# One attention kernel, one slot table: the maxima steps, the output and the maxima rows of each batch get other places

## The chip, the cores and the metric

The kernel runs on one core of a Trainium2 chip. The metric is the time of the whole program on the device in microseconds (us), as the median of several runs. A profile comes from one execution more, taken by the hardware profiler. In it PE is TensorE, PEld its weight loads, DVE VectorE, ACT ScalarE, POOL GpSimd, and SP SyncE, which issues the DMAs.

## What is computed

A block of three layers on x (32 batches, 64 queries, 128 features): cross attention to a context of 1601 keys with 16 heads of 8 features, then a self attention without a softmax, then a mixture of 8 experts. The change touches only the cross attention:

```
q = split_heads(layernorm(x) @ Wq.T + bq)
k = split_heads(ctx @ Wk.T + bk)
v = split_heads(ctx @ Wv.T + bv)
scores = einsum('bhqd,bhkd->bhqk', q, k) / sqrt(8)
scores = where(mask, scores, 1e-9)          # the mask is all ones
attn = softmax(scores, axis=-1)
x = x + (merge_heads(attn @ v) @ Wo.T + bo)
```

## The kernel before

**A batch in tiles.** The 1601 keys of a batch are 13 tiles (KT) of 128 keys, the last of 65. A tile's scores of all heads come from 16 matmuls into one PSUM tile `score` (L771), ScalarE takes the exponential of it into `probs` (L571), and 16 matmuls multiply by V and add into `pvps` (L788). The softmax needs each query's maximum ahead of the scores. It is found in 16 steps per batch: a step (L753) is four matmuls of K and queries into one of the two PSUM tiles `maxps`, and a VectorE reduction (L605) of them. A step may begin when the reduction of the step two before it is done. When all 16 are done, `split_m` on VectorE (L614, L619, L621, L624, L626) takes the maximum over the chunks and splits it into three bf16 parts, four matmuls turn these into rows (`m_rows`, L761), ScalarE copies them to `mrows` (L552), and a DMA (L402) writes them into rows of the queries, so that the score matmuls subtract the maximum. The first scores of a batch wait for that DMA (`m_in`).

**Other work of a batch.** K is projected in four pieces (`k_proj`, L731), each copied by ScalarE (L544) and split by GpSimd into three bf16 parts in four instructions (L490, L492, L493, L495), then written to DRAM and read back into `kst`. V is projected in four pieces (`v_proj`, L738), three of eight matmuls and a last one of two, each copied by VectorE (L635). At the end VectorE copies `pvps` to `oT` (L642, tile 0 of the next batch), TensorE transposes it (`o_back`, L796), and VectorE normalizes (`norm_o`, L648 and L652). K, V, the maxima rows and the transposed output share one PSUM bank, `misc`. So each of these items waits on TensorE until the item before it has been copied out (`evacuated(pe, *misc_before(pos))`); behind an output that is the wait for `att_done`, which the second instruction of L652 gives.

**The order.** It is written out by hand. All engines walk over positions `pos` from FIRST to LAST, one for each tile of the 32 batches (TILES = 416) with some ahead and behind. `MISC` and `MAX_AT` give, as offsets to the batch's tile 0, at which position an item or a step of a batch stands. Modulo 13 every position is one of 13 slots, and a round of 13 slots holds the scores of one batch, the maxima of the next, V of the next two and K of the next three. At each position TensorE issues the scores of tile pos, P·V of tile pos − 1, then the item of `misc` (`other`), then the steps (`maxima`). VectorE issues, if it is their position, `split_m` (slot 8), the copy of `pvps` (slot 0), the V copy, the reductions of the steps, and last the normalization. The slots before:

```
slot   item      steps        slot   item       steps
0      K 0       5            7      -          15
1      -         6, 7         8      K 3        -   (split_m)
2      V 2       -            9      max. rows  0, 1 of the next batch
3      V 3       8, 9         10     V 1        -
4      K 1       10           11     output     2, 3
5      V 0       11, 12       12     -          4
6      K 2       13, 14
```

V 3 is the short piece.

Of the kernel before, what the change touches and what calls it, by code (L numbers as in the profile page):

```python
# [61 lines left out]
class QueryPhase:  # L62
# [154 lines left out]
    def all_true(self, eng):  # L217
# [2 lines left out]


MISC = {-39: ("k", 0), -35: ("k", 1), -33: ("k", 2), -31: ("k", 3), -21: ("v", 0), -16: ("v", 1), -11: ("v", 2),
        -10: ("v", 3), -4: ("m", 0), 24: ("o", 0)}
MAX_AT = {-17: (0, 1), -15: (2, 3), -14: (4,), -13: (5,), -12: (6, 7), -10: (8, 9), -9: (10,), -8: (11, 12),
          -7: (13, 14), -6: (15,)}
SPLIT_M = -5
LOADS = {-48: "ctx", -28: "k_write", -26: "k_read", -4: "m_rows"}
FIRST = -26
TILES = NB * KT
LAST = TILES + 12  # L230
PRIMED = (("k", 0), ("k", 1), ("k", 2), ("k", 3), ("v", 0), ("v", 1))


def batch_at(pos, off):

    b = (pos - off) // KT
    return b if (pos - off) % KT == 0 and 0 <= b < NB else None


def misc_at(pos):  # L240

    for off, (kind, n) in MISC.items():
        b = batch_at(pos, off)
        if b is not None and not (b == 0 and (kind, n) in PRIMED):
            return kind, b, n
    return None


def maxima_at(pos):

    return [(batch_at(pos, off), step) for off, steps in MAX_AT.items() if batch_at(pos, off) is not None
            for step in steps]


def misc_before(pos):

    for back in range(pos - 1, FIRST - 1, -1):
        if misc_at(back):
            return misc_at(back)
    return "v", 0, 1  # L260


def cross_attention(nc, keep, drams, w, late_in):
# [6 lines left out]
    with ExitStack() as ctx:  # L270
# [12 lines left out]
        v = [sb(f"v{i}", [P, KT, NPAIR, VW], F32) for i in range(2)]  # L283
# [47 lines left out]
        def evacuated(eng, kind, b, n):  # L331

            if kind == "v":
                eng.wait_ge(v_evac, b * 4 + (n + 1))
            elif kind == "k":
                eng.wait_ge(k_evac, b * 4 + (n + 1))
            elif kind == "m":
                eng.wait_ge(mrow_evac, b + 1)
            else:
                eng.wait_ge(att_done, b * 2 + 2)  # L340
# [13 lines left out]
        def queries_of(b):  # L354

            return qc[:, :, b * SQ:(b + 1) * SQ]

        def keys_in(eng, b):

            for part in kst_in:  # L360
                eng.wait_ge(part, b * 48 + 48)

        def sync_program(sp):
# [40 lines left out]
            def later():  # L404

                query.store_q(sp, False)
                load_qc(False)
                for name, shape, to_all in LATE_WEIGHTS:
                    src = drams[name].to_broadcast([P, shape[1]]) if to_all else drams[name]
                    sp.dma_start(w[name][:, :], src).then_inc(late_in, 16)  # L410
# [15 lines left out]
            with sp.If(query.all_true(sp)):  # L426
                later()
                for pos in range(FIRST, LAST):
                    for off, what in LOADS.items():
# [43 lines left out]
        def pool_program(pool):  # L473
# [35 lines left out]
            with pool.If(query.all_true(pool)):  # L509
                for pos in range(FIRST, LAST):  # L510
                    item = misc_at(pos)
# [22 lines left out]
        def scalar_program(act):  # L534
# [27 lines left out]
            with act.If(query.all_true(act)):  # L562
                def exponentials(tile):

                    if not 0 <= tile < TILES:
                        return
                    n = keys_of(tile % KT)
                    act.wait_ge(score_ready, tile + 1)
                    if tile >= NPR:
                        act.wait_ge(pv_done, tile - NPR + 1)  # L570
                    nc.scalar.activation(probs[tile % NPR][0:n, :],  # L571
                                         score[0:n, :, :].rearrange("k a c -> k (a c)"), ACT.Exp).then_inc(exp_done, 1)

                for pos in range(FIRST, LAST):
                    exponentials(pos)
# [24 lines left out]
        def vector_program(dve):  # L600
# [65 lines left out]
            with dve.If(query.all_true(dve)):  # L666
                for pos in range(FIRST, LAST):
                    b = batch_at(pos, SPLIT_M)
# [57 lines left out]
        def tensor_program(pe):  # L726
            def k_proj(b, rb, j, buf, bank=misc):
                lo, hi = CH[j]
                if j == 0:
                    pe.wait_ge(ctx_in[buf], rb * 16 + 16)  # L730
                nc.tensor.matmul(bank[:, 0:hi - lo], wk[:, :], ctxT[buf][:, lo:hi], start=True, stop=True)\  # L731
                    .then_inc(k_done, 1)

            def v_proj(b, g, buf):
                t0, t1 = VG[g]
                for t in range(t0, t1):
                    n = keys_of(t)
                    last = nc.tensor.matmul(misc[0:n, (t - t0) * P:(t - t0 + 1) * P],  # L738
                                            ctxT[buf][:, t * P:t * P + n], wv[:, :], start=True, stop=True)
                last.then_inc(v_done, 1)  # L740

            def max_step(b, s, buf, queries, first):
                chunk, quad = s // 4, s % 4
                if not (first and s < 2):
                    pe.wait_ge(max_red, b * 16 + (s - 1))
                    if not isinstance(b, int):
                        pe.sem_inc(max_begun, 1)
                lo, w = MCH[chunk]
                for a in range(2):
                    rows = slice(64 * a, 64 * a + 64)  # L750
                    for side in range(2):
                        pair = 2 * quad + side
                        last = nc.tensor.matmul(maxps[s % 2][64 * side:64 * side + 64, a, 0:w], queries[rows, pair, :],  # L753
                                                kst[buf][rows, pair, lo:lo + w], start=True, stop=True)
                last.then_inc(max_ready, 1)

            def m_rows(b):

                pe.wait_ge(m_parts, b + 1)
                for quad in range(4):  # L760
                    last = nc.tensor.matmul(misc[0:2 * M_PARTS, quad * P:(quad + 1) * P], mparts[:, quad, :],  # L761
                                            ident_b[:, :], start=True, stop=True)
                last.then_inc(mrow_done, 1)
# [29 lines left out]
            def o_back(b):  # L793
                pe.wait_ge(oT_copied, b + 1)
                for r in range(2):
                    last = nc.tensor.transpose(misc[:, r * P:(r + 1) * P], oT[:, r * P:(r + 1) * P], ident[:, :])  # L796
                last.then_inc(oT_back, 1)
# [13 lines left out]
            with pe.If(query.all_true(pe)):  # L811
                def maxima(pos):

                    for b, s in maxima_at(pos):
                        if s == 0:
                            pe.wait_ge(q_in, NSLOT * 16 if (b + 1) * SQ <= 512 else 2 * NSLOT * 16)
                            keys_in(pe, b)
                        max_step(b, s, b % NB3, queries_of(b), b == 0)

                def other(pos):  # L820

                    item = misc_at(pos)
                    if not item:
                        return
                    kind, b, n = item
                    evacuated(pe, *misc_before(pos))
                    if kind == "k":
                        k_proj(b, b // NB3, n, b % NB3)
                    elif kind == "v":
                        v_proj(b, n, b % NB3)  # L830
                    elif kind == "o":
                        o_back(b)
                    else:
                        m_rows(b)

                def score_tile(tile):

                    if 0 <= tile < TILES:
                        b, t = divmod(tile, KT)
                        if t == 0:  # L840
                            pe.wait_ge(m_in, b * 16 + 16)
                        if tile >= 1:
                            pe.wait_ge(exp_done, tile)
                        scores(b, t, b % NB3, queries_of(b))

                def value_tile(tile):

                    if 0 <= tile < TILES:
                        b, t = divmod(tile, KT)
                        p_v(b, t, b % 2, tile % NPR, b == 0)  # L850

                pe.wait_ge(cst, 2)
                for pos in range(FIRST, LAST):
                    score_tile(pos)
                    value_tile(pos - 1)
                    other(pos)
                    maxima(pos)
            with pe.Else():
                def body(b, r, half, known):
                    prev = ("v", 0, 1) if known == 0 else ("o", b - 1, 0)  # L860
# [55 lines left out]
        @block.tensor  # L916
        def _(pe):
            tensor_program(pe)
# [613 lines left out]
```

## Time and profile before

| | us |
|---|---|
| median of 3 runs | 1267.99 |
| lowest and highest | 1264.76, 1268.93 |
| profiled execution, its own time | 1265.53 |
| its span, first to last instruction | 1263.6 |
| TensorE busy in the span | 1101.9 (87%) |
| VectorE busy | 821.3 (65%) |
| ScalarE busy | 637.0 (50%) |
| GpSimd busy | 525.4 (42%) |

The attention's scores run from 124 to 912 us; ahead of them lie the queries and the first batch's K, V and maxima, behind them the two other layers. Busy shares of the whole span are a mean over these stages. The mean granted TensorE clock over the span is 0.938 of full speed.

### The profile page before, as it was taken

The page shows a single profiled execution, that of the slowest core. Times are in us where ns is not written, and L with a number is a line of the kernel's source. Part 1 is how long each engine was busy: PE and PEld are TensorE (multiplying, and loading weights), DVE is VectorE, ACT ScalarE, POOL GpSimd, SP SyncE. Part 2 cuts the span into 40 slices and gives each one's busy share as a digit, 9 for nine tenths or more (in the row PEclk, how much of TensorE's full clock was granted, in tenths as well). Part 3 has the DMA queues.
Part 4 walks back from the last instruction along what each step waited for, and adds up shares of the span by engine and source line. Part 5 has one row for each costly group of instructions (what it writes and reads, how often), then busy time and mean ns, then how long its engine had stood idle before and what let it go on. Part 6 is the DMA issues. An engine that isn't in the chain of part 4 may idle for free. (4 is left out here: it accounts for less than half of the span.)

```text
span 1263.6 us, 41424 instructions
## 1 busy us (share of the span) xinstructions
PE 1101.9 (87%) x18314; PEld 701.5 (56%) x18314; DVE 821.3 (65%) x1431; ACT 637.0 (50%) x767; POOL 525.4 (42%) x631
## 2 busy tenths in 40 slices
PE   2515999999999999999999999998674789999996
PEld 1203555555556555555655555555453657777775
DVE  7625778878787878777877878788168871111115
ACT  1301666666666666666666666665634133333331
POOL 6265556455545555554555455560078120000001
PEclk7656999999999999999999999999977879999999
DMA  6465565565556655665565566552010000000001
GB/s 223 143 206 193 167 193 170 187 186 171 186 183 199 192 178 182 180 189 184 174 186 182 185 190 191 164 162 74 4 35 0 1 1 17 18 17 17 17 17 33
DMA packets 62865, 164.24 MB, mean 130 GB/s; under 512 B 7904, under 2 KB 18784, under 8 KB 62560
## 3 DMA queue, kind: packets, MB, share of 16 engines
q1 hardware_dynamic: 62688, 161.64, 40.9%
q8 instruction: 141, 2.31, 0.8%
q14 instruction: 36, 0.29, 0.1%
HBM read 117.88 MB, written 43.54 MB: 128 GB/s over the span
## 5 line engine op out<-in xcount | busy, mean ns | idle before, releaser
L605 DVE TENSOR_REDUCE mx<-maxps 128x2 f32<-128x802 f32 (+1 forms) x512 | 485.9, 987 | 114.4 <-PE maxps L753 110.5
L571 ACT ACTIVATE probs<-score 128x1024 f32<-128x1024 f32 (+1 forms) x416 | 425.8, 1024 | 242.2 <-PE score L771 239.6
L788 PE MATMUL pvps<-probs,v 128*17 128x128 f32 x6656 | 263.6, 275 | 2.1 <-issue 1.3
L490 POOL CAST kparts<-kf 128x400 bf16<-128x400 f32 (+1 forms) x128 | 67.1, 524 | 341.5 <-ACT kf L544 285.7
L771 PEld LDWEIGHTS score<-qc,kst 64*128 64x128 bf16 x6656 | 123.1, 96 | 134.5 <-ACT probs L571 83.3
L771 PE MATMUL score<-qc,kst 64*128 64x64 bf16 x6656 | 171.4, 192 | 27.4 <-ACT probs L571 27.2
L753 PE MATMUL maxps<-kst,qc 64*64 64x401 bf16 (+1 forms) x2048 | 162.2, 355 | 14.5 <-DMA kst<-k_scr 7.7
L788 PEld LDWEIGHTS pvps<-probs,v 128*17 128x17 f32 x6656 | 146.4, 96 | 24.0 <-issue 3.2
L731 PE MATMUL misc<-ctxT,wk 128*128 128x400 f32 (+1 forms) x252 | 125.5, 581 | 32.3 <-ACT kf L544 19.8
L1403 DVE SCALAR_TENSOR_TENSOR acc<-ps_dn,swe,acc 128x128 f32<-128x128 f32 x128 | 36.0, 344 | 171.9 <-PE ps_dn L1441 154.3
L1337 ACT ACTIVATE hT<-ps_up 128x512 f32<-128x512 f32 x128 | 76.0, 598 | 139.1 <-PE ps_up L1452 139.0
L738 PE MATMUL misc<-wv,ctxT 128*128 128x128 f32 (+1 forms) x832 | 128.3, 294 | 8.6 <-ACT kf L544 6.5
L544 ACT ACTIVATE kf<-misc,bk 128x400 f32<-128x400 f32 (+1 forms) x126 | 75.0, 595 | 109.1 <-PE misc L731 72.0
L635 DVE COPY v<-misc 128x512 f32<-128x512 f32 (+1 forms) x128 | 75.6, 590 | 80.6 <-PE misc L738 80.6
L1441 PEld LDWEIGHTS ps_dn<-wdn,hT 128*128 128x128 f32 x1024 | 119.2, 192 | 14.8 <-issue 14.8
L495 POOL TENSOR_TENSOR kparts<-krest,kparts 128x400 bf16<-128x400 f32 (+1 forms) x128 | 119.7, 935 | 10.0
L492 POOL TENSOR_TENSOR krest<-kf,kparts 128x400 f32<-128x400 f32 (+1 forms) x128 | 119.4, 933 | 10.3
L738 PEld LDWEIGHTS misc<-wv,ctxT 128*128 128x128 f32 (+1 forms) x832 | 102.1, 191 | 36.8 <-issue 19.7
L493 POOL TENSOR_TENSOR kparts<-kf,kparts 128x400 bf16<-128x400 f32 (+1 forms) x128 | 120.4, 940 | 0.0
L1452 PE MATMUL ps_up<-xn3T,wup 128*128 128x512 f32 x256 | 118.3, 606 | 1.2 <-PEq L928 0.9
L1441 PE MATMUL ps_dn<-wdn,hT 128*128 128x128 f32 x1024 | 119.3, 275 | 0.0
L753 PEld LDWEIGHTS maxps<-kst,qc 64*64 64x64 bf16 x2048 | 48.1, 105 | 126.8 <-issue 62.2
(159 smaller groups left out, 699.0 us busy)
## 6 DMA issues: line engine op xcount, KB each, us to landing
kst<-k_scr SPq DMA_DIRECT2D x192, 400.2 KB, 4.2
k_scr<-kparts SPq DMA_DIRECT2D x32, 1200.8 KB, 4.9
ctxT<-in_ctxT SPq DMA_DIRECT2D x32, 800.5 KB, 7.0
kst<-in_mask SPq DMA_DIRECT2D x1, 3202.0 KB, 13.5
q_scr<-kst SPq DMA_DIRECT2D x6, 384.0 KB, 4.5
qc<-q_scr SPq DMA_DIRECT2D x6, 384.0 KB, 6.7
wup<-in_w_up SPq DMA_DIRECT2D x8, 256.0 KB, 2.7
wdn<-in_w_dn SPq DMA_DIRECT2D x8, 256.0 KB, 3.1
```

Source lines behind the costliest of these rows:

```text
L492: nc.gpsimd.tensor_tensor(krest[:, 0:w], f, part(HI), ALU.subtract).then_inc(k_chain, 1)
L493: nc.gpsimd.tensor_tensor(part(MID), f, part(HI), ALU.subtract).then_inc(k_chain, 1)
L495: nc.gpsimd.tensor_tensor(part(LO), krest[:, 0:w], part(MID), ALU.subtract).then_inc(k_split, 1)
L571: nc.scalar.activation(probs[tile % NPR][0:n, :], score[0:n, :, :].rearrange("k a c -> k (a c)"), ACT.Exp).then_inc(exp_done, 1)
L605: nc.vector.tensor_reduce(mx2[:, chunk, 2 * quad:2 * quad + 2], maxps[s % 2][:, :, 0:MCH[chunk][1]], AX.X, ALU.max).then_inc(max_red, 1)
L731: nc.tensor.matmul(bank[:, 0:hi - lo], wk[:, :], ctxT[buf][:, lo:hi], start=True, stop=True)\
L738: last = nc.tensor.matmul(misc[0:n, (t - t0) * P:(t - t0 + 1) * P], ctxT[buf][:, t * P:t * P + n], wv[:, :], start=True, stop=True)
L753: last = nc.tensor.matmul(maxps[s % 2][64 * side:64 * side + 64, a, 0:w], queries[rows, pair, :], kst[buf][rows, pair, lo:lo + w], start=T ...
L771: last = nc.tensor.matmul(score[0:n, a, pair * SQ:(pair + 1) * SQ], kst[buf][rows, pair, t * P:t * P + n], queries[rows, pair, :], start=T ...
L788: last = nc.tensor.matmul(pvps[32 * g:32 * g + VW, r * P:(r + 1) * P], v[p][0:n, t, pair, :], moving[:, pair, :, :], start=(t == 0 and r = ...
L1441: last = nc.tensor.matmul(ps_dn[tb % 2][:, j * P:(j + 1) * P], hT[tb % 2][:, c, j * P:(j + 1) * P], wdn[p][:, c, :], start=(c == 0), stop= ...
L1452: nc.tensor.matmul(ps_up[c][:, :], wup[p][:, c * P:(c + 1) * P], xn3T[:, 512 * tb:512 * tb + 512], start=True, stop=True).then_inc(up_done, 1)
```

## The change

Only the table and the order within one slot change. The steps of a batch are dealt anew: step 8 moves to slot 2 (beside V 2), slot 3 has 9 and 10, slot 4 has 11, slot 5 has 12, slot 6 has 13, slot 7 has 14 and 15; the others stay. The output item moves from slot 11 to slot 12, where step 4 is; on VectorE the normalization then comes behind the reduction of step 4. In slot 9 TensorE issues steps 0 and 1 of the next batch ahead of the maxima rows. LAST grows by one, since the last output is one position later.

```diff
--- before.py
+++ after.py
@@ -220,14 +220,14 @@
 
 
 MISC = {-39: ("k", 0), -35: ("k", 1), -33: ("k", 2), -31: ("k", 3), -21: ("v", 0), -16: ("v", 1), -11: ("v", 2),
-        -10: ("v", 3), -4: ("m", 0), 24: ("o", 0)}
-MAX_AT = {-17: (0, 1), -15: (2, 3), -14: (4,), -13: (5,), -12: (6, 7), -10: (8, 9), -9: (10,), -8: (11, 12),
-          -7: (13, 14), -6: (15,)}
+        -10: ("v", 3), -4: ("m", 0), 25: ("o", 0)}
+MAX_AT = {-17: (0, 1), -15: (2, 3), -14: (4,), -13: (5,), -12: (6, 7), -11: (8,), -10: (9, 10), -9: (11,),
+          -8: (12,), -7: (13,), -6: (14, 15)}
 SPLIT_M = -5
 LOADS = {-48: "ctx", -28: "k_write", -26: "k_read", -4: "m_rows"}
 FIRST = -26
 TILES = NB * KT
-LAST = TILES + 12
+LAST = TILES + 13
 PRIMED = (("k", 0), ("k", 1), ("k", 2), ("k", 3), ("v", 0), ("v", 1))
 
 
@@ -853,8 +853,13 @@
                 for pos in range(FIRST, LAST):
                     score_tile(pos)
                     value_tile(pos - 1)
-                    other(pos)
-                    maxima(pos)
+                    item = misc_at(pos)
+                    if item and item[0] == "m":
+                        maxima(pos)
+                        other(pos)
+                    else:
+                        other(pos)
+                        maxima(pos)
             with pe.Else():
                 def body(b, r, half, known):
                     prev = ("v", 0, 1) if known == 0 else ("o", b - 1, 0)
```

## Rows read from the trace of the kernel before

**Rows 1.** Windows view, attention: busy us of each engine, granted clock, DMA share, GB/s:

```profile
300.00:500.00 200.00, 193.78 (x4164) 117.09 (x4162) 159.34 (x233) 128.86 (x145) 105.13 (x128) 1.00 0.59 184
```

**Rows 2.** Timeline, slots 10 to 1, steady (start us, length us, engine, line, operation):

```profile
517.92 0.41 PE L771 MATMUL score<-qc,kst 64*128 64x64 bf16 x16
...
519.91 0.41 PE L771 MATMUL score<-qc,kst 64*128 64x64 bf16 x16
...
520.81 0.44 PE L796 MATMUL misc<-ident,oT 128*128 128x128 f32 x2
...
521.18 0.53 PE L753 MATMUL maxps<-kst,qc 64*64 64x400 bf16 x8
521.59 1.89 DVE L605 TENSOR_REDUCE mx<-maxps 128x2 f32<-128x800 f32 x2 [0.89 <-PE maxps L753]
...
521.64 0.45 PE L771 MATMUL score<-qc,kst 64*65 64x64 bf16 x16
...
523.30 0.41 PE L771 MATMUL score<-qc,kst 64*128 64x64 bf16 x16 [0.29 <-ACT probs L571]
...
523.63 0.47 DVE L652 TENSOR_TENSOR att<-misc,rec 64x64 f32<-64x64 f32 x2
...
524.20 0.94 PE L731 MATMUL misc<-ctxT,wk 128*128 128x400 f32 x2
...
525.07 0.36 PE L753 MATMUL maxps<-kst,qc 64*64 64x400 bf16 x4
...
525.36 0.41 PE L771 MATMUL score<-qc,kst 64*128 64x64 bf16 x16
```

**Rows 3.** Timeline, slots 6 to 9 of the round before, with GpSimd splits:

```profile
510.32 0.41 PE L771 MATMUL score<-qc,kst 64*128 64x64 bf16 x16
...
512.80 0.41 PE L771 MATMUL score<-qc,kst 64*128 64x64 bf16 x16
...
514.33 0.41 PE L771 MATMUL score<-qc,kst 64*128 64x64 bf16 x16 [0.27 <-ACT probs L571]
...
515.39 0.95 POOL L495 TENSOR_TENSOR kparts<-krest,kparts 128x401 bf16<-128x401 f32 x1
515.65 0.72 DVE L619 TENSOR_SCALAR mparts<-mx 128x8 bf16<-128x8 f32 x1
...
516.10 0.41 PE L771 MATMUL score<-qc,kst 64*128 64x64 bf16 x16
...
516.82 0.17 DVE L626 TENSOR_TENSOR mparts<-mrest,mparts 128x8 bf16<-128x8 f32 x1
516.87 0.52 POOL L490 CAST kparts<-kf 128x400 bf16<-128x400 f32 x1 [0.52 <-ACT kf L544]
```

**Rows 4.** Timeline, three reductions in a row in a round without a normalization:

```profile
147.76 2.79 DVE L605 TENSOR_REDUCE mx<-maxps 128x2 f32<-128x800 f32 x3 [0.52 <-PE maxps L753]
```

**Rows 5.** Timeline, the first batch's maxima being split beside GpSimd:

```profile
114.97 0.52 POOL L490 CAST kparts<-kf 128x400 bf16<-128x400 f32 x1
115.10 0.41 DVE L621 SCALAR_TENSOR_TENSOR mrest<-mx,mparts 128x8 f32<-128x8 f32 x1
115.55 0.18 DVE L624 CAST mparts<-mrest 128x8 bf16<-128x8 f32 x1
115.58 0.89 POOL L492 TENSOR_TENSOR krest<-kf,kparts 128x400 f32<-128x400 f32 x1
115.76 0.74 DVE L626 TENSOR_TENSOR mparts<-mrest,mparts 128x8 bf16<-128x8 f32 x1
```

**Rows 6.** Timeline, last batch: store of its maxima, its first scores:

```profile
888.84 0.75 SPq L402 DMA_DIRECT2D qc<-mrows  x1
...
893.11 0.41 PE L771 MATMUL score<-qc,kst 64*128 64x64 bf16 x16 [0.64 <-ACT probs L571]
```

**Rows 7.** Timeline ahead of all scores: maxima rows copied, next steps:

```profile
117.07 0.59 ACT L552 ACTIVATE mrows<-misc 6x512 bf16<-6x512 f32 x1 [2.95 <-PE misc L761]
...
119.18 0.88 PE L753 MATMUL maxps<-kst,qc 64*64 64x400 bf16 x8 [2.15 <-DMA kst<-k_scr]
```

## The prediction

> **What bounds the kernel now.** I read the windows first. In 200 us of the attention TensorE is busy for 97% at full clock, while VectorE stands at 80%, ScalarE at 64% and DMA at 0.59 [rows 1]. So only what TensorE does or waits for counts, and the question is where in a round of 13 slots it waits. For that I read the timeline and took the start of each slot's scores as the slot's start. Slot 12 begins at 521.64, slot 0 at 523.30, slot 1 at 525.36 [rows 2]; the rounds repeat this to some hundredths.
>
> From those starts each piece of TensorE's work gets a price. Scores and P·V take 0.90 (519.91 to 520.81). Two steps take 0.46 (521.18 to 521.64), one step 0.29 (525.07 to 525.36). A K projection takes 0.87 (524.20 to 525.07), the output transpose 0.37. A slot with one large V alone (slot 10) takes 1.99, so V costs 1.09 [rows 2]. And no slot gets shorter than 1.53: slot 7 has one step, 1.19 by the prices, but its next scores wait for the exponential (512.80 to 514.33), because all scores share one PSUM tile [rows 3]. So a step in a slot with little else is free up to 1.53, and beside K or V it costs its price.
>
> **The change slot by slot.** I price each slot by these rows, with the work left in it and the waits that come last.
>
> Slot 2 gets step 8 beside a large V: 1.99 + 0.29 = 2.28, so +0.29 us. Slot 3 keeps two steps, now 9 and 10, but step 10 needs the buffer of step 8, whose reduction comes behind the V copy; I walk it to end 1.42 after slot 3's start, where step 10 is wanted at 1.44: +0.04. Slot 4 keeps one step: 0. Slot 5 loses one of two steps beside V: 0.46 − 0.29 = −0.17. Slot 6 now lasts 2.48 (510.32 to 512.80) [rows 3], 0.25 over its prices, since its steps wait for reductions; with K and one step it is slot 0's 2.06 [rows 2]: −0.42. Slot 7 gets a second step: 0.90 + 0.46 is under 1.53, so 0. Slot 11 loses the transpose: it lasts 1.73 now and falls to the floor of 1.53: −0.20. Slot 12 lasts 1.66; with the transpose it needs 0.90 + 0.04 (a 65-row tile, estimate) + 0.37 + 0.29 = 1.60, so 0. Up to here the change gains 0.46 us a round.
>
> **The wait that this makes, in slot 0.** The normalization is issued on VectorE behind the steps of its slot. Now it follows reductions 2 and 3: they start at 521.59, end 1.89 later at 523.48, and the normalization ends at 524.10 (523.63 + 0.47), 0.62 after them. K of slot 0 takes the same PSUM bank and waits for it; it starts at 524.20, which is its natural place, 0.90 after the slot's scores [rows 2]. There is no slack. After the change the normalization stands behind reductions 2, 3 and 4. Count from slot 11's start. Steps 2 and 3 are issued at 0.90 and their reductions start at 1.31 (0.41 later, as 521.18 to 521.59) and end at 3.20. Slot 12 starts at 1.53, its transpose at 2.47, step 4 at 2.84, so reduction 4 starts at 3.25 and ends at 4.24. Without the transpose ahead of it three reductions take 2.79, which would end at 4.10 [rows 4]: about the same. The normalization ends at 4.24 + 0.62 = 4.86 and K may start at some 4.94 (the 0.08 is an estimate: K now starts 0.10 after it). Slot 0 starts at 1.53 + 1.66 = 3.19 and wants K at 4.09. TensorE stands still for 0.85 us; queued behind K are step 5 and all later scores, and nothing hides it. Bounds: 0.7 (reductions end at 4.10 and no latency) to 1.0.
>
> It happens where slot 12 has an output and slot 0 a K projection. By the offsets K 0 of batches 5 to 31 follows the outputs of batches 0 to 26: 27 times.
>
> **Maxima rows behind steps 0 and 1, in slot 9.** Slot 9 lasts 1.82 now, and by the prices it could be 1.71. The parts are ready at 516.99 (516.82 + 0.17) and the next scores start 0.93 later with two steps (0.46) between, so a wait for the parts plus the rows costs 0.47 [rows 2, 3]. After the change steps come first, which hides 0.46 of it, but the parts are later: reductions 14 and 15 both come from slot 7, ready like 6 and 7 in slot 1, and I walk the split to start at the slot 9 boundary, against 0.76 ahead of it now. The first of its operations then meets GpSimd. Now the 128x8 scaling lasts 0.72 and ends at 516.37, right after GpSimd's subtraction (515.39 + 0.95), and the rest of the chain takes 0.62. GpSimd's K 2 work ends 6.02 after slot 6's start, and slot 9 will begin 2.06 + 1.53 + 1.77 = 5.36 after it; so the scaling ends 0.69 into slot 9. The difference at L621 follows at 0.73 to 0.90. GpSimd's next cast runs from 0.77 (516.87 against 516.10) to 1.29 [rows 3], over the cast at L624 and the last operation at L626. The first batch shows such a meeting. There L621 started inside GpSimd's cast and ended with it (115.51 against 115.49), L624 started at 115.55, 0.03 ahead of GpSimd's subtraction at 115.58, and L626 then waited for that subtraction and took 0.74 instead of 0.17 [rows 5]. Here L621 is through, so I let L624 be held in its place, to 1.31, and L626 slip in as L624 did, from 1.35 to 1.53: next scores at 1.53 + 0.47 = 2.00, +0.18. If L624 is not held, L626 is, to 1.31, and the slot lasts 1.78, −0.04. If L624 is held and L626 then loses, it ends with a GpSimd subtraction of 0.89 that begins at 1.38 (115.58 − 114.97 = 0.61 after its cast), at 2.29, and the slot lasts 2.76, +0.94.
>
> The Trainium skill (SBUF — State Buffer, Who interferes with whom) says that GpSimd and a VectorE instruction with two SBUF inputs or in a 2-port mode shut each other out for a whole instruction, whoever issued first. The wait of L626 in the first batch agrees with it. By the rule a cast in a 2-port mode is held, the sum as below; no row shows L624 held, and if it never is, the sum is 30 × 0.22 = 7 us less.
>
> **What moves with it.** ScalarE copies the rows later and its next exponential waits some 0.3, hidden by V in slot 10, which leaves 0.46 to the floor. SyncE stores them some 2.7 into slot 9, 4.4 us ahead of slot 0's scores; in the last batch the store at 888.84 was in time for scores at 893.11, 4.27 later, that waited for an exponential alone [rows 6]: 0. V 1 in slot 10 needs the copy too, which ends ahead of it: 0. No other DMA changes its place. Only ahead of the first scores it costs: the steps there wait for keys until 119.18 and end at 120.06, and the rows, copied at 117.07 while TensorE had nothing else, now come behind them. V 1 waits for rows and copy, 0.47 + 0.59 [rows 7]: +1.1 once. At the end the last normalization comes a slot later beside nothing: 0.
>
> **Sum.** Slot 0: 27 × 0.85 = +23.0. Slot 2: 31 × 0.29 = +9.0. Slot 3: 31 × 0.04 = +1.2. Slot 9: 30 × 0.18 = +5.4. First scores: +1.1. Slot 5: 30 × 0.17 = −5.1. Slot 6: 29 × 0.42 = −12.2. Slot 11: 29 × 0.20 = −5.8. Together +16.6. The profiled execution took 1265.53 (span 1263.6 and 1.9 around it) and comes to 1282.1; the median of the runs stands 2.5 above it, so I forecast 1284 for a median.
>
> **Rivals.** (a) K of slot 0 is not held. All else stands, −6.4 in all: 1261.6, faster. For it would speak that reductions 2 to 4 start 0.37 earlier than with a transpose ahead; against it, that K has no slack today. It decides where the hold is under 6.4 / 27 = 0.24 us; I find 0.85. Chance 0.08. (b) The split loses against GpSimd in every round: 30 × 0.76 = +22.8, 1307. For it: it happened once [rows 5], and the margin is 0.03 us. Against it: in those rows the operation right behind a held one slipped in. The lock rule above leaves both open. Chance 0.12. (c) The hold is partly eaten, by the order in which VectorE's reductions finish or by a chain that I priced too high, and the whole ends near nothing, 1264 to 1272: 0.04. The forecast itself has 0.76, with a range of its own from the bounds above, 0.7 to 1.0 on the hold (±4) and −0.04 to +0.3 in slot 9 (−7 to +4): 1273 to 1293.
>
> **Range and signs.** The range 1270 to 1300 holds the forecast's own and the near part of (b), and leaves (a) out. A measurement of this kernel can tell 0.3%, 3.8 us. Faster by more, (a): 0.09. Within it: 0.05. Slower: 0.86.
>
> **What would show it.** In the profile after, each steady round is 0.57 longer than now. K of slot 0 starts 1.7 to 1.8 after its scores, with the wait put down to the normalization at L652, and is preceded by three reductions. Slot 6 lasts 2.06, slot 11 1.53, slot 2 2.28. Slot 9 lasts 1.8 to 2.1, and 2.7 where (b) holds, with L626 at 0.7 instead of 0.17. I am wrong if K starts 0.9 after its scores, or if the maxima store comes too late for slot 0's scores.

## The result

The changed kernel takes 1282.2 us in the median of 7 runs (1277.26 to 1285.35), against 1267.99 of the kernel before; the ratio is 1.0104, with a 95% interval of 1.0075 to 1.0132. It is slower by about 1%, 14 us, where 1284 and +16.6 were forecast. The profiled execution took 1283.33 with a span of 1281.5, 17.9 more than before.

The timeline of the changed kernel over slots 11, 12, 0 and the start of 1 answers to [rows 2, 4]:

```profile
503.60 0.41 PE L771 MATMUL score<-qc,kst 64*128 64x64 bf16 x16
...
504.50 0.53 PE L753 MATMUL maxps<-kst,qc 64*64 64x400 bf16 x8
504.92 2.93 DVE L605 TENSOR_REDUCE mx<-maxps 128x2 f32<-128x800 f32 x3 [0.52 <-PE maxps L753]
...
505.13 0.45 PE L771 MATMUL score<-qc,kst 64*65 64x64 bf16 x16
...
506.07 0.44 PE L796 MATMUL misc<-ident,oT 128*128 128x128 f32 x2
...
506.44 0.36 PE L753 MATMUL maxps<-kst,qc 64*64 64x400 bf16 x4
...
506.79 0.41 PE L771 MATMUL score<-qc,kst 64*128 64x64 bf16 x16
...
507.99 0.48 DVE L652 TENSOR_TENSOR att<-misc,rec 64x64 f32<-64x64 f32 x2
...
508.52 0.94 PE L731 MATMUL misc<-ctxT,wk 128*128 128x400 f32 x2 [0.77 <-DVE att L652]
...
509.39 0.36 PE L753 MATMUL maxps<-kst,qc 64*64 64x400 bf16 x4
...
509.69 0.41 PE L771 MATMUL score<-qc,kst 64*128 64x64 bf16 x16
```

The three reductions now stand together (504.92, 2.93 for three), and the normalization ends at 508.47, behind them. K 0 starts at 508.52, 1.73 after its slot's scores at 506.79, where it was 0.90 before. Slot 11 lasts 1.53 (503.60 to 505.13), slot 12 1.66 as before, slot 0 2.90.

The waits of the changed kernel from 150 to 870 us (engine and line, whom it waited for: us in all, times, longest) name it:

```profile
PE misc L731 <- DVE att L652: 20.7, 27, 0.8
...
PE misc L761 <- DVE mparts L626: 5.4, 22, 0.3
...
PE maxps L753 <- DMA kst<-k_scr: 3.4, 3, 1.6
```

The wait for the normalization comes 27 times. Before, only a 0.2 us gap of the weight load stood there. The page of the changed kernel (busy time of each engine; the K projection's group with its idle time at the end) shows TensorE hardly busier than before, 1106.4 against 1101.9 us, in a span that is 17.9 longer. The idle time ahead of K was 32.3 and is 53.0 now, 20.7 of it for L652:

```profile
PE 1106.4 (86%) x18314; PEld 707.1 (55%) x18314; DVE 820.6 (64%) x1431; ACT 637.5 (50%) x767; POOL 525.8 (41%) x631
...
L731 PE MATMUL misc<-ctxT,wk 128*128 128x400 f32 (+1 forms) x252 | 125.0, 579 | 53.0 <-DVE att L652 20.7
```

Slots 6 to 9 answer to [rows 3]:

```profile
519.60 0.41 PE L771 MATMUL score<-qc,kst 64*128 64x64 bf16 x16
...
521.67 0.41 PE L771 MATMUL score<-qc,kst 64*128 64x64 bf16 x16
...
523.20 0.41 PE L771 MATMUL score<-qc,kst 64*128 64x64 bf16 x16
...
524.68 0.96 POOL L495 TENSOR_TENSOR kparts<-krest,kparts 128x401 bf16<-128x401 f32 x1
...
524.97 0.41 PE L771 MATMUL score<-qc,kst 64*128 64x64 bf16 x16
...
525.22 0.45 DVE L619 TENSOR_SCALAR mparts<-mx 128x8 bf16<-128x8 f32 x1
...
525.71 0.17 DVE L621 SCALAR_TENSOR_TENSOR mrest<-mx,mparts 128x8 f32<-128x8 f32 x1
525.73 0.54 POOL L490 CAST kparts<-kf 128x400 bf16<-128x400 f32 x1
...
525.91 0.39 DVE L624 CAST mparts<-mrest 128x8 bf16<-128x8 f32 x1
526.33 0.17 DVE L626 TENSOR_TENSOR mparts<-mrest,mparts 128x8 bf16<-128x8 f32 x1
526.34 0.91 POOL L492 TENSOR_TENSOR krest<-kf,kparts 128x400 f32<-128x400 f32 x1
...
526.96 0.41 PE L771 MATMUL score<-qc,kst 64*128 64x64 bf16 x16
```

Slot 6 lasts 2.07 and slot 9 1.99 (524.97 to 526.96). In slot 9 the scaling (L619) ends with GpSimd's subtraction, L624, a cast of 8 elements, takes 0.39 instead of 0.18 and ends right after GpSimd's cast that began at 525.73, and L626 starts 0.01 ahead of GpSimd's next subtraction.

The distance between the 65-row scores of one batch and the next is a round. It is 24.82 us before and 25.34 now in most rounds, +0.52. Over 27 rounds this gives +14; the rest is in single rounds that are longer than their neighbours. The longest of them, 28.22, has this wait in its slot 9 (timeline), and behind it these windows (span, length, busy time of the five engines, granted clock, DMA share, GB/s):

```profile
372.63 0.53 PE L753 MATMUL maxps<-kst,qc 64*64 64x400 bf16 x8 [1.64 <-DMA kst<-k_scr]
...
373.95 1.05 PE L788 MATMUL pvps<-probs,v 128*17 128x128 f32 x16
...
377.23 0.63 PE L788 MATMUL pvps<-probs,v 128*17 128x128 f32 x16
```

```profile
370.00:372.00 2.00, 0.99 (x33) 0.64 (x32) 1.34 (x5) 1.51 (x2) 1.82 (x3) 1.00 0.98 243
372.00:374.00 2.00, 1.37 (x32) 0.88 (x36) 0.96 (x2) 0.48 (x1) 1.92 (x3) 0.84 0.34 138
374.00:376.00 2.00, 2.00 (x23) 1.51 (x22) 0.93 (x2) 1.09 (x2) 0.13 (x1) 0.50 0.11 28
376.00:378.00 2.00, 2.00 (x45) 1.50 (x44) 0.69 (x1) 0.66 (x1) 0.00 (x0) 0.81 1.01 394
```

TensorE waited 1.64 for keys that had not landed. It then worked without a gap, but the granted clock went from 1.00 to 0.50 (the 1.2 GHz level) and was back at 1.00 some four us later; a P·V group took 1.05 in that time and 0.63 after it. The round is 2.88 over the usual one, so the lower clock cost some 1.2 on top of the wait (an estimate, by the difference).

### The profile page after: what moved, and what is told of

The parts are those of the page before. It is cut to its first block and busy times, and to the rows that moved or that the text cites. A ratio compares the mean times of both kernels' runs of the same rounds, so it can differ in the third digit from the quotient of the medians.

```text
span 1281.5 us, 41424 instructions
## 1 busy us (share of the span) xinstructions
PE 1106.4 (86%) x18314; PEld 707.1 (55%) x18314; DVE 820.6 (64%) x1431; ACT 637.5 (50%) x767; POOL 525.8 (41%) x631
## 5 line engine op out<-in xcount | busy, mean ns | idle before, releaser
L605 DVE TENSOR_REDUCE mx<-maxps 128x2 f32<-128x802 f32 (+1 forms) x512 | 491.1, 987 | 134.0 <-PE maxps L753 131.8
L771 PE MATMUL score<-qc,kst 64*128 64x64 bf16 x6656 | 171.7, 192 | 14.4 <-ACT probs L571 11.4
L753 PE MATMUL maxps<-kst,qc 64*64 64x401 bf16 (+1 forms) x2048 | 165.8, 357 | 19.6 <-DMA kst<-k_scr 15.3
L731 PE MATMUL misc<-ctxT,wk 128*128 128x400 f32 (+1 forms) x252 | 125.0, 579 | 53.0 <-DVE att L652 20.7
L753 PEld LDWEIGHTS maxps<-kst,qc 64*64 64x64 bf16 x2048 | 53.0, 104 | 136.5 <-issue 88.7
## 6 DMA issues: line engine op xcount, KB each, us to landing
kst<-in_mask SPq DMA_DIRECT2D x1, 3202.0 KB, 12.9
```

The costliest lines, as they stand in the source:

```text
L605: nc.vector.tensor_reduce(mx2[:, chunk, 2 * quad:2 * quad + 2], maxps[s % 2][:, :, 0:MCH[chunk][1]], AX.X, ALU.max).then_inc(max_red, 1)
L771: last = nc.tensor.matmul(score[0:n, a, pair * SQ:(pair + 1) * SQ], kst[buf][rows, pair, t * P:t * P + n], queries[rows, pair, :], start=T ...
```

## The experiments

Each kernel ran beside the kernel before on one chip, whose median there lay between 1266.4 and 1271.2; the ratio is to that one, so kernels of different chips are compared by their ratios and not by their medians. "Round" is the usual distance between two batches' 65-row scores in the profile, known to 0.01 us; "over" is what the 27 rounds 2 to 28 take above 27 such rounds, known to some 0.3. Both come from a single profiled execution of each kernel.

| kernel | median us | ratio to before (95%) | round | over |
|---|---|---|---|---|
| before | 1267.99 | | 24.82 | 3.2 |
| changed | 1282.2 | 1.0104 (1.0075 to 1.0132) | 25.34 | 4.6 |
| changed, normalization first | 1268.58 | 0.9984 (0.9957 to 1.0011) | 24.50 | 12.4 |
| changed, output back in slot 11 | 1270.59 | 0.9992 (0.9969 to 1.0015) | 24.70 | 4.9 |
| changed, rows first in slot 9 | 1291.32 | 1.0147 (1.0107 to 1.0187) | 25.80 | 1.8 |
| before, output in slot 12 | 1285.24 | 1.0104 (1.0063 to 1.0146) | 25.45 | 3.4 |
| before, steps first in slot 9 | 1274.23 | 1.0037 (1.0016 to 1.0058) | 24.66 | 11.0 |
| normalization first, pairs | 1268.18 | 0.9974 (0.9953 to 0.9996) | 24.35 | 15.9 |
| normalization first, six reads | 1265.33 | 0.9971 (0.9949 to 0.9993) | 24.50 | 14.3 |
| before, six reads | 1272.52 | 1.0020 (1.0003 to 1.0037) | 24.81 | 12.9 |
| normalization first, pairs, three reads | 1248.81 | 0.9826 (0.9794 to 0.9857) | 24.35 | 2.1 |
| changed, GpSimd behind the split | 1282.17 | 1.0092 (1.0058 to 1.0125) | 25.13 | 7.9 |
| changed, three reads | 1272.4 | 1.0041 (1.0024 to 1.0058) | 25.34 | 1.1 |
| before, three reads | 1260.7 | 0.9947 (0.9924 to 0.9970) | 24.81 | 1.1 |

**The hold of K 0, taken away.** VectorE issues the normalization ahead of the reduction of step 4:

```diff
-                    for b, s in maxima_at(pos):
-                        reduce_step(b, s)
                     if item and item[0] == "o":
                         norm_o(item[1], item[1] // 2, item[1] % 2)
+                    for b, s in maxima_at(pos):
+                        reduce_step(b, s)
```

> The changed kernel, with VectorE's normalization issued ahead of the reduction of step 4 in slot 12. If the loss is K 0 held by a normalization behind three reductions (0.85 us, 27 times), the hold goes whole: slot 0 back to 2.06 and the median at 1282.2 - 23.0 = 1259, below the kernel before. If the loss came from single steps beside K and V and from the split against GpSimd, the time stays within 3 us of 1282. If the reductions of steps 4 and 5, now later, hold steps 5 to 7 instead, slots 0 and 1 together get back less than 0.85.

The timeline of this kernel in slot 0, and its wait for keys from 150 to 870 us:

```profile
523.23 0.41 PE L771 MATMUL score<-qc,kst 64*128 64x64 bf16 x16
523.40 0.47 DVE L652 TENSOR_TENSOR att<-misc,rec 64x64 f32<-64x64 f32 x2
...
523.90 0.99 DVE L605 TENSOR_REDUCE mx<-maxps 128x2 f32<-128x800 f32 x1
...
524.14 0.94 PE L731 MATMUL misc<-ctxT,wk 128*128 128x400 f32 x2
```

```profile
PE maxps L753 <- DMA kst<-k_scr: 11.6, 10, 3.2
```

The normalization ends at 523.87, reduction 4 starts behind it, and K 0 starts 0.91 after its scores. The round falls by 0.84, from 25.34 to 24.50, as expected. The median falls by less: 1268.58 instead of 1259. Of the 9.6 between them 2.8 is the chip, on which the kernel before took 1270.79; the rest is in the rounds over the usual length, which hold 12.4 us instead of 4.6. The steps' wait for keys is 11.6 us in 10 rounds, against 3.4 in 3 rounds of the changed kernel and 0.8 in 2 of the kernel before. So the hold is shown, and something is shown that the prediction did not have: shorter rounds run into the keys.

**The output back, and the output alone.** First the changed kernel with the output in slot 11, then the kernel before with it in slot 12:

```diff
-        -10: ("v", 3), -4: ("m", 0), 25: ("o", 0)}
+        -10: ("v", 3), -4: ("m", 0), 24: ("o", 0)}
-LAST = TILES + 13
+LAST = TILES + 12
```

> The changed kernel, with the output item back in slot 11 where it stood before (steps and slot 9 as changed). Hold theory: no hold, slot 11 back to 1.73: 1282.2 - 23.0 + 5.8 = 1265, near the kernel before. Rival (steps and split make the loss): 1280 or more.

> The kernel before, with the output item moved to slot 12 alone. Hold theory: 27 x 0.85 - 29 x 0.20 = +17 us, 1285, the whole loss of the change by this part. Rival: the move only empties slot 11, -6 us, 1262.

The wait of TensorE for the normalization in the second of these kernels, from 150 to 870 us, is the changed kernel's own:

```profile
PE misc L731 <- DVE att L652: 20.7, 27, 0.8
```

Both came out by the theory of the hold: a round of 24.70 without the output's move, a round of 25.45 with it alone, and with it alone the whole loss, ratio 1.0104 as for the change itself. (The first median is 1270.59 where 1265 was expected; half of that is the chip, and the ratio's interval holds the 0.9976 that 1265 would be.) The other parts of the change, all together, leave the time where it was (0.9992): the 3.2 us that their steady rounds gain are in single rounds (4.9 over instead of 3.2) and in the last three rounds, which take 67.7 instead of 65.1.

**The order in slot 9.** The changed kernel with the maxima rows first again, and the kernel before with steps 0 and 1 first:

```diff
-                    item = misc_at(pos)
-                    if item and item[0] == "m":
-                        maxima(pos)
-                        other(pos)
-                    else:
-                        other(pos)
-                        maxima(pos)
+                    other(pos)
+                    maxima(pos)
```

> The changed kernel, with the maxima rows ahead of steps 0 and 1 in slot 9 again. If the split ends 1.53 into slot 9, held by GpSimd, slot 9 lasts 1.53 + 0.47 + 0.46 = 2.46 instead of 1.99: +14 us, 1296. If the order hides nothing: within 3 us of 1282.

> The kernel before, with steps 0 and 1 ahead of the maxima rows in slot 9 alone. The parts are ready 0.89 into the slot there, so the order hides the wait and slot 9 falls from 1.82 to 1.71: steady rounds of 24.71, -3 us. If step 0, now 0.45 earlier, meets keys that have not landed, more rounds than the kernel before's are over 25 and the -3 is eaten: 1267 to 1272.

In the first of the two, slot 9 lasts 2.45 (timeline):

```profile
527.54 0.41 PE L771 MATMUL score<-qc,kst 64*128 64x64 bf16 x16
...
529.21 0.38 PE L761 MATMUL misc<-ident_b,mparts 128*6 128x128 bf16 x4 [0.70 <-DVE mparts L626]
...
529.52 0.53 PE L753 MATMUL maxps<-kst,qc 64*64 64x400 bf16 x8
...
529.99 0.41 PE L771 MATMUL score<-qc,kst 64*128 64x64 bf16 x16
```

So with this deal of the steps the order is worth 0.46 a round. The whole time shows less than the 14 us expected: the ratio is 1.0147 against 1.0104, some 5.5 us, and the profile's span is 7.9 longer. Of the 12.4 in steady rounds 2.8 comes back in single rounds (1.8 over instead of 4.6) and 1.6 ahead of the first 65-row scores; there it is 4.87 from the landing of the keys to the first scores, instead of 6.31. In the kernel before it takes 0.16 off a round, to 24.66, a little more than the 0.11 expected. Yet that kernel is slower, 1.0037: its rounds hold 11.0 us over the usual length, and its steps wait 7.8 us for keys where the kernel before has 0.8. Step 0 asks for the keys 0.46 earlier in its slot.

**Fewer single steps.** The kernel with the normalization first, and steps 8 to 11 in pairs:

```diff
-MAX_AT = {... -12: (6, 7), -11: (8,), -10: (9, 10), -9: (11,),
+MAX_AT = {... -12: (6, 7), -10: (8, 9), -9: (10, 11),
```

> The kernel with the normalization first, and step 8 out of slot 2: steps 8 and 9 in slot 3, 10 and 11 in slot 4. By the prices slot 2 gives 0.29 back and slot 4 takes 0.17: steady rounds of 24.36 to 24.38. Key theory (a round cannot be shorter than the way of the next keys through GpSimd and DRAM): the gain of 4 us is eaten by waits for keys, the time stays at that of the normalization first, within 3 us. Rival (nothing but TensorE's slots sets the time): 4 us less than it.

The round is 24.35, 4.0 us less in 27 rounds, and in the profile late rounds take 3.5 of it back (15.9 over instead of 12.4). The medians agree with that but do not show it: the intervals of the two ratios, 0.9974 and 0.9984, are too wide to tell 4 us.

**Reads of the keys.** The six reads of a batch's keys go two at a time. With the wait taken out they are all issued at once, first in the kernel with the normalization first, then in the kernel before:

```diff
-                    if j >= 2:
-                        sp.wait_ge(kst_in[j % 2], b * 48 + 16 * (j // 2))
```

> The kernel with the normalization first, and all six reads of a batch's keys issued at once instead of two at a time. Key theory: the keys land earlier, no step waits for them, all steady rounds are 24.50 and the 14 us that the rounds of the normalization first had over 24.50 fall to a few: 1258 to 1261. Rival (the reads are bound by the DMA engines, or the long rounds have another cause): the same 1266 to 1269.

> The kernel before, with the six reads at once alone. Its rounds lose some 4 us over 24.82 to late keys, so at most -4 us: 1264 to 1268 where the kernel before has 1268. If the reads at once disturb other transfers, slower.

No step waits for keys any more, but neither kernel comes to what the late keys alone had promised. With the normalization first the rounds are no more even (14.3 over instead of 12.4), and in the kernel before they are less so (12.9 instead of 3.2); it gets a little slower, 1.0020. The waits of TensorE in this last kernel from 150 to 900 us, and two windows around one of them:

```profile
PE pvps L786 <- issue: 6.5, 11, 1.1
...
PE score L769 <- issue: 2.6, 5, 1.2
```

```profile
206.00:207.50 1.50, 1.40 (x35) 0.63 (x33) 1.21 (x2) 0.40 (x1) 1.42 (x3) 1.00 1.06 305
207.50:208.50 1.00, 0.08 (x4) 0.08 (x8) 1.00 (x2) 0.62 (x1) 0.63 (x1) 1.00 0.93 218
```

TensorE stands in the middle of a group of scores or of P·V and waits for nothing that the profile shows, 16 times and up to 1.2 us. At the one at 208 us the DMA engines are full, at a share of 0.93 behind 1.06. That instructions came late because their transfers stood behind the keys would fit it, and the trace bears it out only in part. A 16 KB instruction packet is under way from 207.44 to 208.41, and TensorE goes on at 208.42. But of the 13 waits of 0.3 us or more only 6 end within 0.2 us of the end of such a packet, and 2 of 15 in the other kernel with six reads. The cause stays open.

**Three reads at a time.** With three semaphores in place of two, in the kernel with the normalization first and pairs (the two places that wait for all keys of a batch count 32 for each semaphore instead of 48, and are left out here):

```diff
-... [sem(f"kst_in{i}") for i in range(2)] ...
+... [sem(f"kst_in{i}") for i in range(3)] ...
-                    if j >= 2:
-                        sp.wait_ge(kst_in[j % 2], b * 48 + 16 * (j // 2))
+                    if j >= 3:
+                        sp.wait_ge(kst_in[j % 3], b * 32 + 16)
```

> The kernel with the normalization first and steps in pairs, and three of a batch's six key reads in flight instead of two. Its steady rounds have a floor of 24.35. If the late keys alone cost it its 16 us over that floor, three reads at once take most of them away without the waits without a releaser that six at once brought: 1256 to 1262. If the DMA engines cannot carry the keys faster whatever their order, the rounds over the floor stay: 1265 to 1269.

1248.81, ratio 0.9826 (0.9794 to 0.9857), the fastest kernel of this study, by more than the 1256 to 1262 expected. Its profile's span is 19.7 shorter than with two reads: 13.8 in single rounds (2.1 over instead of 15.9), 3.8 ahead of the first 65-row scores, which start at 145.6 instead of 149.3, and the rest in the first and the last three rounds. The expectation had counted the single rounds alone. The waits of TensorE in it from 150 to 900 us:

```profile
PE pvps L788 <- issue: 1.2, 3, 0.8
...
PE maxps L753 <- DMA kst<-k_scr: 0.9, 2, 0.6
```

A read takes 4.3 us in the median with two in flight, 5.5 with three and 7.0 with six. So three pairs last 12.9 and two triples 11.0, by estimate 1.9 less. By the landings in the trace, a batch's last read lands 15.9 us behind its write with two in flight and 13.6 with three, in the median: 2.3 less, and the steps' wait for keys falls from 14.4 us in 8 rounds to 0.9 in 2 (150 to 870 us). Six in flight bring no more: 13.9 and 14.0 in the two kernels that have them.

> The changed kernel, with three key reads in flight instead of two. The hold of K 0 stays, so steady rounds stay at 25.34; keys come in time, so the 5 us over that floor and some 4 us ahead of the first scores go: 1273 to 1276. The distance to the kernel before with three reads is then the prediction's sum without late keys, 27 x 0.52 and the ends, 13 to 16 us.

> The kernel before, with three key reads in flight. Steady rounds stay at 24.82; the 3 us over that floor and some 4 us ahead of the first scores go: 1260 to 1264. If three in flight bring waits as six did, 1268 or more.

With three reads the changed kernel (1272.4) and the one before (1260.7) are 11.7 apart, somewhat under the 13 to 16 expected. Both have nearly even rounds, and from the first to the last 65-row scores the profiles differ by 774.2 − 760.6 = 13.6 us. That is the change's price without late keys: 27 × 0.52 = 14.0, and single rounds and the ends a little either way.

**GpSimd behind the split.** The changed kernel, with GpSimd's work on K 3 behind VectorE's split:

```diff
                     if item and item[0] == "k":
+                        if item[2] == 3 and item[1] >= 2:
+                            pool.wait_ge(m_parts, item[1] - 1)
                         split_k(item[1], item[2], False)
```

> The changed kernel, with GpSimd's split of K 3 waiting until VectorE has split the maxima. If the cast of GpSimd holds L624 and so the parts, it is through at 0.18, the parts come 1.3 into slot 9 instead of 1.53, and the slot lasts 1.78: steady rounds of 25.13, up to -6 us, 1276; GpSimd's work and the keys come some 0.5 later, which can take a part of it back. If L624 takes 0.39 for another reason than GpSimd's cast, slot 9 stays at 1.99 and the time at 1282 or above.

Its slot 9 (timeline; the two added lines move line numbers behind them by two, so that L626 is the cast and L628 the last operation):

```profile
525.84 0.41 PE L773 MATMUL score<-qc,kst 64*128 64x64 bf16 x16
...
526.76 0.18 DVE L626 CAST mparts<-mrest 128x8 bf16<-128x8 f32 x1
526.98 0.17 DVE L628 TENSOR_TENSOR mparts<-mrest,mparts 128x8 bf16<-128x8 f32 x1
...
527.21 0.52 POOL L490 CAST kparts<-kf 128x400 bf16<-128x400 f32 x1 [0.72 <-DVE mparts L628]
...
527.61 0.41 PE L773 MATMUL score<-qc,kst 64*128 64x64 bf16 x16
```

The cast takes 0.18 again, GpSimd's own comes at 527.21, behind it, and the slot lasts 1.77. The collision is shown: it was worth 0.22 a round. The total hardly moved (1282.17, ratio 1.0092 against 1.0104): of the 5.7 us that 27 rounds gained, 3.3 went into longer single rounds (7.9 over instead of 4.6), with keys written some 0.6 later in the round and asked for in shorter rounds, and in the profile the first 65-row scores came 2.4 later. Most of that last part is not the edit's doing: the second batch's keys, which it does not touch, landed at 119.53 instead of 117.67.

## Why the prediction came out

**The floor of 1.53 and the prices.** They held to 0.02 in every slot: slots 2, 3, 5, 6 and 11 measured 2.28, 1.75, 2.28, 2.07 and 1.53, where 2.28, 1.77, 2.28, 2.06 and 1.53 were forecast.

**The hold of K 0.** Forecast 0.85, 27 times; measured 0.84 (slot 0 at 2.90 against 2.06), 27 times. It is shown by taking it away and by doing it alone. Rival (a) is out.

**Slot 9.** Forecast 2.00 by a course of three meetings with GpSimd; measured 1.99, and each came as walked: the scaling held by GpSimd's subtraction, L624 held by its cast, L626 just ahead of the next subtraction. Rival (b), that L626 loses, happened only in the first batch's split, ahead of all scores (0.74); in every later round L626 took 0.17, by a margin of 0.01 us in the rows above. With a margin that small it is luck as much as forecast, and the prediction had given the rival a chance of 0.12. The Trainium skill (SBUF — State Buffer, Who interferes with whom) says that GpSimd and a VectorE instruction with two SBUF inputs or in a 2-port mode shut each other out for a whole instruction. The trace agrees for the cast: it took 0.39 beside GpSimd's cast, in 29 of 32 batches, and 0.18 in every batch of the kernel before.

**Steady sum.** Forecast +0.57 a round, measured +0.52. Slots 3, 9 and 0 each came 0.02 under their forecast, slot 6 0.01 over it.

**The first scores: missed.** Forecast +1.1; the scores started at 123.98 instead of 124.23. The wait itself came as walked: from the landing of the keys to the first scores it was 5.05 before and is 6.31 now, +1.26. But the keys landed 1.5 us earlier in this execution, 117.67 against 119.18. The prediction took their landing as fixed; in the profiles with two reads at a time it lies anywhere from 117.7 to 121.0, so a term of 1.1 us there cannot be seen in a comparison of two executions.

**Late keys: not in the sum.** This is the step that the prediction lacked. It priced steps 0 and 1 ahead of the rows as a gain and never asked what step 0 itself waits for. The batch's keys are split, written, read back and wanted by step 0 in slot 9 of the next round. The time for that is a round plus step 0's place in its slot: before 24.82 + 1.36 = 26.2, changed 25.34 + 0.90 = 26.2. The two are the same: the longer round pays for the earlier step, which fits that few rounds of the changed kernel were late. Where only one of them moves, it shows. With 25.6 (the order alone) the rounds are 11.0 us over, with 25.4 (the normalization first) 12.4, with 25.3 (pairs) 15.9, but with 26.8 (the output alone) 3.4 and with 27.8 (rows first) 1.8. The kernel with GpSimd behind the split has 26.0, less the 0.6 by which its keys are written later, and 7.9. The output back in slot 11 lies off this line with 25.6 and 4.9, so the distance is a rule of thumb here and not a law. That keys are the cause is shown by the three reads: they change nothing else in the kernel, and they leave 0.9 to 2.1 us over.

**The whole account.** From the first to the last 65-row scores: 27 rounds +14.2, longer single rounds +1.4, the last three rounds +3.0, the first −0.6, together 18; with −0.3 ahead of them and +0.2 behind, this is the 17.9 us between the two profiles. The +3.0 is late keys again: the first of those three rounds (with V but without K) took 26.43 against 23.59, with a wait of 2.2 for keys in it, and with three reads it took 22.77. The forecast's 16.6 had 15.5 and 1.1 in other places. So the hold, the slots and slot 9 are what it named, but that its total lies between the 14.2 us of the medians and the 17.9 of the profiles is in part luck: late keys in the last rounds made good for what was not lost at the start and for the 0.05 a round.

## What to carry to other kernels

A hand-written order has two kinds of slack: the work of the slot, and the distance from a produced value to its use across engines. Price the first from the timeline, slot by slot; then, for each item that moves, list the instruction queued ahead of it on every engine that it passes, because an item moved away from a full slot on TensorE landed behind a third reduction on VectorE. And before a round is made shorter, measure the longest chain that leaves it and comes back through DMA, since that chain and not the engines may set the next bound.

## What was not expected of the hardware

Two, three and six reads of 400 KB in flight took 4.3, 5.5 and 7.0 us each, and in the kernel before the middle was best (ratios 1, 0.9947 and 1.0020): a batch's last key landed 15.3, 13.6 and 14.0 us behind its write, and six came with waits of TensorE in the middle of matmul groups, up to 1.2 us, which nothing in the profile releases. An operation of 8 elements on VectorE took 0.39 instead of 0.18 beside a GpSimd cast, and 0.74 instead of 0.17 beside a subtraction. A wait of 1.64 us on a TensorE at full clock was followed by some four us with the clock partly at the 1.2 GHz level, which cost some 1.2 us more.
